# Two arrays in place of three for the scattered block results of an expert layer

### What is the reference?

```python
def _swiglu(x, w13_, w2_):
    gu = x @ w13_.T
    g, u = jnp.split(gu, 2, axis=-1)
    return jax.nn.silu(g) * u @ w2_.T

scores = jax.nn.softmax(x @ gate_w.T, axis=-1)
topk_w, topk_ids = lax.top_k(scores, TOP_K)          # 6 of 16
topk_w = topk_w / (topk_w.sum(-1, keepdims=True) + 1e-20)
combine = jnp.einsum('tk,tke->te', topk_w, jax.nn.one_hot(topk_ids, E))

def body(acc, ew):
    w13_e, w2_e, c_e = ew
    return (acc + c_e[:, None] * _swiglu(x, w13_e, w2_e), None)
out, _ = lax.scan(body, jnp.zeros_like(x), (w13, w2, combine.T))
out = out + _swiglu(x, sw13, sw2)
```

### What does the change do?

The number of arrays goes from 3 to 2. Even blocks then scatter to the output and odd blocks to the one `routed_sum` array that is left; every wait on `y_added` counts by two arrays; one array is cleared at the start, and one is added at the end.

```diff
--- before.py
+++ after.py
@@ -48,7 +48,7 @@
 ROWS = E * REGION + P
 FULL = TOKENS * TOP // P
 NBLK = FULL + E
-ARRAYS = 3
+ARRAYS = 2
 Y_BUFS = 4
 DUMP = P
 GATE_LINKS = 7
```

### What does the profiler show before the change?

The page is one execution under the profiler, slowest core; times in us unless marked ns, Lnnn a source line. Parts: engine busy times, 40 slices in busy tenths (PEclk is TensorE's granted clock), DMA queues, the critical chain, the costliest instruction groups (busy, mean ns, idle before and its releaser), DMA issues.

```text
span 800.0 us, 16121 instructions
## 1 busy us (share of the span) xinstructions
PE 672.3 (84%) x4614; PEld 607.4 (76%) x4614; DVE 513.4 (64%) x1536; ACT 378.8 (47%) x1056; POOL 458.2 (57%) x496
## 2 busy tenths in 40 slices
PE   3899999999957898898989887498999999999910
PEld 2788888888845777787778776498998989889910
DVE  3789898988844777777677765155555555555600
ACT  2677777777710322333243233155555556555610
POOL 6345636454612666756676665066776767767730
PEclk9999999999968999989999997599999999999975
DMA  3383222222210232222223223757777777777767
GB/s 101 105 272 102 74 90 74 90 86 84 79 50 24 66 98 90 94 96 85 94 93 97 87 75 119 161 92 115 129 126 121 126 124 127 125 118 124 121 103 139
DMA packets 67691, 83.57 MB, mean 104 GB/s; under 512 B 7856, under 2 KB 61744, under 8 KB 67120
## 3 DMA queue, kind: packets, MB, share of 16 engines
q0 software_dynamic: 21280, 32.31, 23.6%
q1 hardware_dynamic: 46352, 50.51, 21.9%
HBM read 43.53 MB, written 43.45 MB: 109 GB/s over the span
## 4 chain that ended last, share of the span: by engine, by line
PE 28%; DMA 14%; POOL 12%; issue 8%; DVE 3%; ACT 1%; SPq 0%; POOLq 0%; DVEq 0%
PE bank L1421 6%; POOL routed_rows L646 5%; DMA scratch<-routed_rows 4%; DMA out_x<-scratch 3%; PE bank L1412 3%; DMA routed_sum<-scratch 3%; PE bank L1238 2%; PE bank L1240 2%; PE bank L1239 2%; POOL routed_sum L675 2%; PE bank L1541 2%; POOL scratch L380 2%; PE bank L1457 2%; DMA out_x<-routed_sum 2%; DMA scratch<-in_ctx_t 2%
## 5 line engine op out<-in xcount | busy, mean ns | idle before, releaser
L675 POOL DMA_INDIRECT routed_sum<-scratch x74 | 115.2, 1557 | 46.8 <-ACT scratch L835 40.6
L646 POOL DMA_INDIRECT routed_rows<-scratch,slots x96 | 96.8, 1009 | 27.4 <-issue 27.4
L1088 DVE SCALAR_TENSOR_TENSOR scratch<-scratch,bank 128x176 f32<-128x176 f32 x112 | 44.6, 399 | 104.1 <-ACT scratch L818 104.1
L1238 PE MATMUL bank<-wu_hi,xT_hi 128*128 (+1 forms) x288 | 97.1, 337 | 2.7 <-DVE xT_lo L1210 1.2
L1239 PE MATMUL bank<-wu_lo,xT_hi 128*128 (+1 forms) x288 | 94.4, 328 | 0.0
L1240 PE MATMUL bank<-wu_hi,xT_lo 128*128 (+1 forms) x288 | 94.2, 327 | 0.0
L675 POOL DMA_INDIRECT out_x<-scratch x38 | 59.3, 1560 | 44.4 <-ACT scratch L835 39.3
L729 ACT ACTIVATE scratch<-bank,nmax 128x128 f32<-128x128 f32 x256 | 72.0, 391 | 18.1 <-DVE nmax L928 17.8
L1421 PE MATMUL bank<-ident,scratch 128*128 128x128 f32 x576 | 77.3, 294 | 0.0
L1421 PEld LDWEIGHTS bank<-ident,scratch 128*128 128x128 f32 x576 | 75.6, 212 | 0.2
L1462 PE MATMUL bank<-wd_hi,hT_hi 128*128 (+1 forms) x144 | 53.4, 371 | 22.6 <-DVE hT_lo L1101 22.4
(11 more groups left out here) (185 smaller groups left out, 1833.5 us busy)
## 6 DMA issues: line engine op xcount, KB each, us to landing
scratch<-routed_rows SPq DMA_DIRECT2D x112, 136.5 KB, 2.6
scratch<-in_w_up SPq DMA_DIRECT2D x16, 396.0 KB, 3.2
scratch<-in_w_dn SPq DMA_DIRECT2D x16, 288.0 KB, 3.8
routed_sum<-pad_row SPq DMA_DIRECT2D x2, 2176.0 KB, 11.9
scratch<-in_x SPq DMA_DIRECT2D x32, 128.0 KB, 2.1
out_x<-routed_sum POOLq DMA_DIRECT2D x2, 2048.0 KB, 12.7
scratch<-in_ctx_t SPq DMA_DIRECT2D x16, 192.0 KB, 2.4
routed_rows<-pad_row SPq DMA_DIRECT2D x17, 136.5 KB, 5.9
```

The lines of the kernel that those rows point to most:

```text
L646: g.indirect_dma_start(xs, bass.IndirectOffsetOnAxis(ap=slots[:, t.p * 8 + k:t.p * 8 + k + 1], axis=0), rows[t.p], None).then_inc(x_scatte ...
L675: g.indirect_dma_start(targets[b % ARRAYS], bass.IndirectOffsetOnAxis(ap=ids, axis=0), y_out[b % Y_BUFS], None, compute_op=ALU.add).then_i ...
L1238: mm(out_ap, s_hi, m_hi, start=first, stop=False, skip_group_check=True)
```

### How long did it take before?

| what | value |
| --- | --- |
| time, median of 3 runs | 805.94 us (804.08 to 807.46) |
| the profiled execution: its own time | 801.7 us |
| its span in the trace | 800.0 us |
| mean granted TensorE clock | 0.931 of full speed |
| TensorE busy | 672.3 us (84%) |
| VectorE busy | 513.4 us (64%) |
| GpSimd busy | 458.2 us (57%) |
| ScalarE busy | 378.8 us (47%) |

### What did the forecast say?

The prediction took the array additions behind the GpSimd scatter stage to set the end: 806 us, less 13 for the dropped addition, plus 6 for the closer wait, gave 799 us, with a range of 791 to 809.

### Faster or slower?

New time over old: 1.016, so slower.

The changed kernel takes 820.01 us as the median of 4 runs (815.32 to 820.75), the kernel before beside it 806.49 us: the ratio is 1.016, with a 95% interval of 1.0115 to 1.0204. The forecast was 799 us, with a range of 791 to 809.

A forecast was written before the change was run, and what follows sets the result against it.

The forecast's parts named there:

- the dropped addition: At the kernel's end, the second whole-array addition lies on the path that sets the end; removing it saves 13.1 us.
- the landing two back: In the block stage, a scatter waits for its own array's previous landing: two blocks back after the change, three before.
- the least spacing: In the block stage, the spacing can't fall under about 2.09 us, against an average of 2.19 us a block before.
- (3.9 + 0.28) / 2 = 2.09 us: Spacing floor between scatters with two arrays: landing plus time to the next issue, halved; undisturbed blocks lose 0.10 us each.
- The 0.28 us: Time from a landing to the next issue, read between the two end additions and applied to the scatters.
- The 3.9 us: Median time of a scatter's landing from the start of its issue in the kernel before; 3.6 us at best.
- stalls would absorb half of the loss: In the block stage, GpSimd catches up while it would have idled, so 6 us is taken of at most 11.
- the closer wait: In the block stage, scatters waiting two blocks back instead of three add 6 us.
- The way to the other side: Late-released row and result buffers delay loads, TensorE stalls: 0.18 us a block, 20 us, 813 us; slower by over 0.5%: 0.20.

### Why was the prediction wrong?

The main cause of the measured outcome is the wait for a landing two blocks back. With two arrays, each array's loop is one landing (from the scatter's start until its rows have arrived), 4.17 us in the mean, and 0.75 us from the landing to the next scatter, 4.92 us for two blocks. That is 2.46 us a block where the stage had run at 2.19, so that 111 spacings cost 29.5 us by the traces, more than twice the 13.0 us that the dropped addition gave. With the wait moved to two blocks back alone, three arrays and both additions kept, the kernel took 827.71 us against 800.88, with a spacing of 2.47 us. By the medians that wait alone cost 26.8 us and leaving out one addition alone gave 11.3 us; the difference of 15.5 us is near the 13.5 us that the change cost.

- That the dropped addition lies on the path and is worth 13.1 us was right: the stretch behind the last scatter's start shrank from 34.17 to 21.20 us, and with one addition left out alone the kernel took 789.63 us against 800.88.
- That the scatter would now wait for the landing two back, and that half of a landing and a release is the least spacing, was right: with one array, where a whole loop is the spacing, it measured 4.59 us.
- The step that failed is the size of that least spacing, "(3.9 + 0.28) / 2 = 2.09 us", which measured 2.46 us. The 0.28 us was read between the two additions at the end, where the code waits first for the landing and then for something long done. Ahead of a scatter GpSimd also stands at two waits in a row, but the wait for the landing is the second; there the trace shows 0.75 us. With the two waits in the other order it was 0.27 us, the spacing 2.32 us and the time 797.99 us against 798.81 for the kernel before. The 3.9 us was a median over all landings, which it still is in the changed kernel; the ones that the chain of waits runs through had 4.17 us in the mean. Loads beside them are the likely reason: with those loads cut to almost nothing the landings in the chain had 3.87 us and the spacing was 2.32 us too, though that kernel also scattered to the same rows again and again.
- That stalls would absorb half of the loss, which left 6 us for the closer wait, followed from the 2.09 us and fell with it: the term measured 29.5 us. A least spacing of 2.09 us under a mean of 2.19 leaves room for stalls to absorb a lag; one of 2.46 us leaves none, and every block pays the difference.
- The way to the other side that the prediction named, buffers released late so that TensorE stalls anew, gave a time (813 us) that is near, but not by its mechanism. TensorE did stall longer for loaded rows, its weight loads 40.5 us in place of 16.6, as the waits of the two kernels show. But with 10 row buffers in place of 8 and 6 result buffers in place of 4 the spacing was 2.48 us, no shorter. In the changed kernel's chain of waits between the first scatter and the last, loads of rows have 4.5% and landings of scatters 73%: for the most part the stalls are what TensorE does while the scatters set the pace.

The kernel keeps the wait for the scatter before on the same array. The Trainium skill, page "DMA: Bandwidth & Descriptors", section "Rules for kernel authors", says that an accumulating DMA reads its destination and writes it later, so that another write to the same bytes in between is lost, and that the earlier DMA's semaphore has to be waited for. No run here shows a lost addition, as all of them kept that order.

The same page of the Trainium skill, section "Anatomy of one DMA — SWDGE (gpsimd) path", fits a DMA issued by GpSimd as about 2.0 us fixed and bytes over 436 GB/s, most of the fixed part the receipt from the target memory; for 128 rows of 1 KB that makes an estimate of 2.3 us. This case's trace has more, 3.9 us in the median from the start of the issue to the landing; 1.56 us of that is the issue on GpSimd, and what is left behind it, 2.3 us, is as long as the estimate. The same page of the Trainium skill, section "Latency and other measured facts", says that a lighter load on the DRAM makes that fixed part smaller. With the loads beside the scatters cut to almost nothing the trace agrees in direction, with a mean landing in the chain of 3.87 us in place of 4.17; whether the DRAM, the shared DMA engines or the repeated target rows did it, no run here tells apart.

### What carries over to other kernels?

A ring of n destinations, each held until its last scatter has landed, issues no faster than (landing + release) / n: here 4.59 us with one and 2.46 us with two, while with three the stage ran at 2.19 us and no scatter started less than 1.57 us behind the landing it waits for. Compare that with the pace of the rest of the stage before a ring is shortened, since below it there is slack and above it every block pays. Take the release (the time from the landing to the next start) from the same pair of waits, in the same order, and the landing from those that are waited for, with the same loads beside them. Where GpSimd stands at two waits ahead of an indirect DMA, write the one that mostly ends last first: in the changed kernel this alone took the time to 797.99 us, against 798.81 us with three arrays, by one run each.

### What did the runs show of the hardware that was not expected?

The order in which two waits on GpSimd are written ahead of an indirect DMA decides what a late event costs: 0.75 us from the event to the start if the late one is the second wait, 0.27 us if it is the first, for a landing as for a result of ScalarE. The second wait is an instruction of its own ahead of the DMA, and the first is carried by the DMA's instruction: the changed kernel has 110 separate waits for landings and one for a result, and with the order swapped it has none for landings and 111 for results. With the order swapped the changed kernel's spacing fell from 2.46 to 2.32 us, by one run. What GpSimd does in the 0.71 us between the end of the separate wait and the start of the DMA, the rows don't show, and it stays open.

In the chain of waits the landing of a scatter of 128 rows took 3.80 us in the mean with one array, that is one scatter in flight at a time, and 4.17 us with two arrays and so two in flight. With two in flight and small loads it was 3.87 us, so the second scatter in flight does not explain the longer landings by itself. The loads are the likely cause, but the kernel with small loads also scattered to the same rows again and again, and no run here separates the two.
